# Two changes to a one-core block: score products split over the two halves of the array's rows, and expert matmuls in three fp32r passes

### What does this kernel compute?

```python
h = _layernorm(x) * (1 + ca) + sa
q, k, v = h @ Wq.T, h @ Wk.T, h @ Wv.T      # 32 maps of D = 8, 16 key maps, 8 value heads of 16
scores = einsum('bhtd,bhsd->bhts', q * SCALING, k) + causal_mask
probs = softmax(scores)                     # per map, 512 x 512
aw = probs[:, :, 0] - lam_full * probs[:, :, 1]
attn = einsum('bhts,bhse->bhte', aw, v)
attn = attn * rsqrt(mean(attn * attn) + EPS) * g * (1 - LAMBDA_INIT)
x = x + ga * (attn @ Wo.T)
h = _layernorm(x) * (1 + cb) + sb
shared = (silu(h @ sw1.T) * (h @ sw3.T)) @ sw2.T          # hidden width 341
gates = top-2 of softmax(h @ wr.T) over 8 experts, made to sum to 1
routed = sum over e of gates[e] * ((silu(h @ ew1[e].T) * (h @ ew3[e].T)) @ ew2[e].T)
x = x + gb * (shared + routed)
```

### What was edited?

Attention: six of the nine products of parts are kept (48 rows instead of 72), stored once per product to HBM; key map 0 with its two query maps lies in partitions 0 to 50, key map 1 with its two in partitions 64 to 114, and matmuls on the two halves are issued in turn, into different PSUM banks. The order of the exponentials follows that. Two of the small VectorE operations per group, the difference and the square, and the scaling by 1/VD move to GpSimd; the sum of the squares stays on VectorE. Experts: weights, rows and hidden values are each split into a rounded part and a rest of type fp32r, and each product is made of three matmuls (high by high, high by low, low by high). The shared expert's weights are split during attention, the eight routed experts' during the first nine shared tiles (ScalarE rounds, VectorE subtracts). The width of 341 is padded to 342.

```diff
+PAIRS = [(0, 1), (0, 0), (0, 2), (1, 0), (1, 1), (2, 0)]
+Q_AT = {i: [n for n, p in enumerate(PAIRS) if p[0] == i] for i in range(NPART)}
+K_AT = {j: [n for n, p in enumerate(PAIRS) if p[1] == j] for j in range(NPART)}
+QKROWS = len(PAIRS) * D
 QKMROWS = QKROWS + NPART
+HALF = P // 2
+ORDER = [0, 2, 1, 3]
...
-UPC = 2 * KT * HID
+HIDP = HID + 1
+UPC = 2 * KT * HIDP
...
-NSTORE = 3 * NPART
+NSTORE = 3 * len(PAIRS)
+NLOAD = 4
...
-        w_shared = sb("w_shared", [P, WC], f32)
+        raw_shared = ctx.enter_context(ExitStack())
+        w_raw_shared = sb("w_raw_shared", [P, WC], f32, raw_shared)
+        raw_shared.close()
+        w_shared_lo = sb("w_shared_lo", [P, WC], f32r)
+        w_shared_hi = sb("w_shared_hi", [P, WC], f32r)
...
-        w_all = sb("w_all", [P, NEXP * WC], f32, ffn)
-        hid = sb("hid", [P, NHC, P], f32, ffn)
+        w_all_hi = sb("w_all_hi", [P, NEXP * WC], f32r, ffn)
+        raw_experts = ffn.enter_context(ExitStack())
+        w_raw = sb("w_raw", [P, NEXP * WC], f32, raw_experts)
+        raw_experts.close()
+        w_all_lo = sb("w_all_lo", [P, NEXP * WC], f32r, ffn)
+        hid_hi = sb("hid_hi", [P, NHC, P], f32r, ffn)
+        hid_lo = sb("hid_lo", [P, NHC, P], f32r, ffn)
...
-        q_x = [sb(f"q_x{u}", [QKMROWS, GM, T], bf16, early) for u in range(UNROLL)]
-        k_x = [sb(f"k_x{u}", [QKMROWS, 2, T], bf16, early) for u in range(UNROLL)]
+        q_x = [sb(f"q_x{u}", [P, 2, T], bf16, early) for u in range(UNROLL)]
+        k_x = [sb(f"k_x{u}", [P, T], bf16, early) for u in range(UNROLL)]
...
+        def piece(e, p, part):
+
+            at = max(e - 1, 0) * WC + p * UPC // 2
+            rows, cols = (slice(0, P), slice(at, at + UPC // 2)) if p < 2 else (slice(0, HC), slice(at, at + NHC * E))
+            return (((w_raw_shared, w_shared_hi, w_shared_lo) if e == 0 else (w_raw, w_all_hi, w_all_lo))[part])[rows, cols]
...
                 sp.wait_ge(part3, b + 1)
                 for t in range(2):
+                    rows = q_parts[b * KVH + 4 * t:b * KVH + 4 * t + 4].rearrange("g r c t -> g r (c t)")
                     for i in range(NPART):
-                        sp.dma_start(q_parts[b * KVH + 4 * t:b * KVH + 4 * t + 4, :, i].rearrange("g d c t -> g d (c t)"),
-                                     qk_part[b % 2][:, t, i, :]).then_inc(stored[b], 16)
+                        for n in Q_AT[i]:
+                            sp.dma_start(rows[:, n * D:(n + 1) * D], qk_part[b % 2][:, t, i, :]).then_inc(stored[b], 16)
+                rows = k_parts[b * KVH:(b + 1) * KVH].rearrange("g r c t -> g r (c t)")
                 for j in range(NPART):
-                    sp.dma_start(k_parts[b * KVH:(b + 1) * KVH, j].rearrange("g d c t -> g d (c t)"),
-                                 qk_part[b % 2][:, 2, j, :]).then_inc(stored[b], 16)
+                    for n in K_AT[j]:
+                        sp.dma_start(rows[:, n * D:(n + 1) * D], qk_part[b % 2][:, 2, j, :]).then_inc(stored[b], 16)
             def load(g, u):
-                sp.dma_start(q_x[u][0:QKROWS], q_parts[ds(g, 1)].rearrange("g d i c t -> (g d i) (c t)")
-                             .unsqueeze(0).broadcast_to([NPART, D * NPART, GM * T])).then_inc(qk_in[u], 16)
-                sp.dma_start(k_x[u][0:QKROWS], k_parts[ds(g, 1)].rearrange("g j d c t -> (g j d) (c t)")
-                             .unsqueeze(1).broadcast_to([NPART * D, NPART, 2 * T])).then_inc(qk_in[u], 16)
+                for h in range(2):
+                    sp.dma_start(q_x[u][h * HALF:h * HALF + QKROWS], q_parts[g, :, 2 * h:2 * h + 2]).then_inc(qk_in[u], 16)
+                    sp.dma_start(k_x[u][h * HALF:h * HALF + QKROWS], k_parts[g, :, h]).then_inc(qk_in[u], 16)
             def send_max(g, u, par):
                 sp.wait_ge(max_copied, g + 1)
-                sp.dma_start(q_x[u][QKROWS:QKMROWS], max_T[par][:, :]).then_inc(max_in[u], 16)
+                for h in range(2):
+                    sp.dma_start(q_x[u][h * HALF + QKROWS:h * HALF + QKMROWS], max_T[par][h * NPART * 2:(h + 1) * NPART * 2]
+                                 ).then_inc(max_in[u], 16)
...
+            def square_heads(g):
+
+                w = o_w[:, :, :, :, :].rearrange("p n h s e -> p (n h) s e")
+                pool.wait_ge(heads_read, g + 1)
+                if g:
+                    pool.wait_ge(normed, g)
+                pool.tensor_tensor(o_d[:, :, :, :].rearrange("p n h e -> p (n h) e"), w[:, :, 0, :], w[:, :, 1, :], ALU.add
+                                   ).then_inc(differed, 1)
+                pool.wait_ge(differed, g + 1)
+                pool.tensor_tensor(o_sq[:, :, :, :], o_d[:, :, :, :], o_d[:, :, :, :], ALU.mult).then_inc(square, 1)
+
             def scale_heads(g):
-
-                pool.wait_ge(square, g + 1)
-                pool.tensor_tensor(o_ss[:, :, :], o_ss[:, :, :], minus_half[:, :, 0:2], ALU.pow).then_inc(rooted, 1)
-                pool.wait_ge(rooted, g + 1)
+                pool.wait_ge(summed, g + 1)
+                own.link(pool.tensor_scalar(o_ss[:, :, :], o_ss[:, :, :], 1.0 / VD, EPS, ALU.mult, ALU.add))
+                own.link(pool.tensor_tensor(o_ss[:, :, :], o_ss[:, :, :], minus_half[:, :, 0:2], ALU.pow))
                 pool.tensor_tensor(attn[:, :, ds(g * 2 * VD, 2 * VD)].rearrange("p n (h e) -> p n h e", e=VD),
                                    o_d[:, :, :, :], o_ss[:, :, :].unsqueeze(3).broadcast_to([P, NB, 2, VD]),
                                    ALU.mult).then_inc(normed, 1)
-
...
+            def low_weights(p):
+
+                pool.wait_ge(w_hi_ready, p + 1)
+                pool.tensor_tensor(piece(0, p, 2), piece(0, p, 0), piece(0, p, 1).bitcast(f32), ALU.subtract
+                                   ).then_inc(w_lo_ready, 1)
+
+            def turn(g, u):
+                if u == 1 and 2 <= g // UNROLL <= PIECES + 1:
+                    low_weights(g // UNROLL - 2)
+                if g >= 2:
+                    square_heads(g - 2)
+                cut_future(g, u)
+                if g >= 2:
+                    scale_heads(g - 2)
+
...
+            def round_weights(e, p):
+
+                act.wait_ge(w_in[e], weights_count(e))
+                act.activation(piece(e, p, 1), piece(e, p, 0), ACT.Copy).then_inc(w_hi_ready, 1)
+
...
+                if u == 3 and 1 <= n <= PIECES:
+                    round_weights(0, n - 1)
...
-            def keep_turned(i):
+            def round_rows(i):
                 act.wait_ge(rows_t, i + 1)
                 if i >= 2:
                     act.wait_ge(v3_mm, i - 1)
-                act.activation(hT2[i % 2][:, :, :], bank(0, slice(0, KT * P)).rearrange("p (k t) -> p k t", t=P),
-                               ACT.Copy).then_inc(hT2_done, 1)
+                act.activation(hT_hi[i % 2][:, :, :], bank(0, slice(0, KT * P)).rearrange("p (k t) -> p k t", t=P),
+                               ACT.Copy).then_inc(hT_hi_done, 1)
...
+            def round_hidden(i):
                 act.wait_ge(hh_t, i + 1)
                 if i:
                     act.wait_ge(y_mm, i)
-                act.activation(hid[0:HC, :, :], ps[0:HC, 3, 0:NHC * P].rearrange("p (c t) -> p c t", t=P),
-                               ACT.Copy).then_inc(hid_done, 1)
+                act.activation(hid_hi[0:HC, :, :], ps[0:HC, 3, 0:NHC * P].rearrange("p (c t) -> p c t", t=P),
+                               ACT.Copy).then_inc(hid_hi_done, 1)
...
+                if i == 0:
+
+                    for b in range(B):
+                        act.wait_ge(h2_kept[b], 16)
+                if i < NEXP:
+                    for p in range(PIECES):
+                        round_weights(NEXP - i, p)
...
-                maps = range(GM) if k < 2 else range(2 * (k % 2), 2 * (k % 2) + 2)
-                each = (1, 2, 1, 1)[n] if n else 4
+                each = 2 if k < 2 else 1
                 cols = (n + 1) * P
-                for m, c in enumerate(maps):
-                    o = ps[:, pair(k) + m // each, (m % each) * cols:(m % each + 1) * cols]
-                    mm(o, q_x[u][0:QKROWS, c, n * P:(n + 1) * P], k_x[u][0:QKROWS, c // 2, 0:cols],
-                       m % each == 0, False)
-                for h in range(len(maps) // each):
+                for m in range(each):
+                    c = m if k < 2 else k % 2
+                    for h in range(2):
+                        mm(ps[:, pair(k) + h, m * cols:(m + 1) * cols],
+                           q_x[u][h * HALF:h * HALF + QKROWS, c, n * P:(n + 1) * P],
+                           k_x[u][h * HALF:h * HALF + QKROWS, 0:cols], m == 0, False)
+                for h in range(2):
                     o = ps[:, pair(k) + h, 0:each * cols].rearrange("p (m s) -> p m s", m=each)[:, :, n * P:cols]
                     last = mm(o, ident_b[:, :], mask_ts[:, :].unsqueeze(1).broadcast_to([P, each, P]), False, True)
...
             def scores(k, u):
                 o = bank(ring(f"S{k}"))
```

(155 more changed lines are left out.)

53 lines of the change are left out of this document (21 added, 32 removed).

### What did one profiled run look like?

One profiled execution on the slowest core, in us unless ns is written; L12 is line 12 of the kernel. 1 busy time (PEld: TensorE's weight loads), 2 busy tenths in 40 slices (PEclk: granted clock), 3 DMA queues, 4 the chain that ended last, 5 costly groups with the idle time before them and its releaser, 6 DMA issues.

```text
span 710.6 us, 11839 instructions
## 1 busy us (share of the span) xinstructions
PE 625.3 (88%) x4125; PEld 386.0 (54%) x4125; DVE 435.6 (61%) x995; ACT 320.5 (45%) x590; POOL 270.7 (38%) x421
## 2 busy tenths in 40 slices
PE   2793767999999999999999876498999999999992
PEld 2451332544545544454454466376777677777772
DVE  5552852889898888888887668637222232223326
ACT  0351033777777777777777511132222232223230
POOL 5200010555555555555555630011334444444422
PEclk9997655999999999999999988599999999999997
DMA  9034281111111111111110069920112222223229
GB/s 299 13 115 160 79 235 43 53 53 51 51 52 45 50 45 50 51 53 52 53 53 2 2 152 269 216 39 9 44 54 94 89 92 89 92 89 104 86 72 303
DMA packets 56410, 63.13 MB, mean 89 GB/s; under 512 B 15316, under 2 KB 47452, under 8 KB 56353
## 3 DMA queue, kind: packets, MB, share of 16 engines
q1 hardware_dynamic: 47840, 43.43, 21.6%
q0 software_dynamic: 4992, 14.47, 6.6%
q10 hardware_dynamic: 3520, 4.49, 1.8%
HBM read 46.73 MB, written 16.15 MB: 88 GB/s over the span
## 4 chain that ended last, share of the span: by engine, by line
PE 71%; DVE 15%; DMA 6%; SPq 4%; issue 2%; ACT 1%; POOL 1%; DVEq 0%; ACTq 0%; POOLq 0%
PE ps L839 48%; PE ps L890 11%; DVE mx L1241 5%; PE ps L1068 2%; PE ps L896 2%; PE ps L1046 2%; DMA k_parts<-qk_part 1%; PE ps L863 1%; DVE xn L1160 1%; DMA gb_bc<-mod_rows 1%; SPq L348 1%; DVE bst L1136 1%; DMA q_x<-max_T 1%; DVE xn L1152 1%; DVE xn L1156 1%
## 5 line engine op out<-in xcount | busy, mean ns | idle before, releaser
L637 ACT ACTIVATE probs<-ps 128x512 f32<-128x512 f32 x320 | 185.8, 595 | 88.4 <-PE ps L839 79.0
L1241 DVE TENSOR_REDUCE mx<-ps 128x4 f32<-128x512 f32 (+2 forms) x192 | 192.1, 1041 | 44.4 <-PE ps L839 44.4
L839 PE MATMUL ps<-q_x,k_x 75*128 75x384 bf16 (+3 forms) x512 | 120.0, 309 | 11.3 <-DMA q_x<-max_T 10.4
L839 PE MATMUL ps<-k_x,q_x 72*128 72x384 bf16 (+3 forms) x512 | 107.2, 313 | 3.4 <-DVE mx L1241 1.2
L839 PE MATMUL ps<-w_all,hT 128*128 x312 | 96.2, 450 | 0.0
L890 PE MATMUL ps<-probs,v_all 128*32 128x512 f32 (+3 forms) x1024 | 90.1, 449 | 0.0
L508 POOL TENSOR_TENSOR o_ss<-o_ss,minus_half 128x8 f32<-128x8 f32 x32 | 52.5, 1641 | 79.8 <-DVE o_ss L1279 79.8
L502 POOL TENSOR_SCALAR_AFFINE_SELECT probs<-probs 128x512 f32<-128x512 f32 x128 | 78.7, 625 | 0.0
L724 ACT ACTIVATE sil<-ps 128x341 f32<-128x341 f32 x55 | 25.1, 457 | 105.3 <-PE ps L839 105.3
L559 POOL DMA_INDIRECT y_rows<-y_sb,to_row x39 | 39.0, 1001 | 82.3 <-DVE y_sb L1448 82.3
L839 PEld LDWEIGHTS ps<-q_x,k_x 75*128 75x128 bf16 x512 | 39.8, 99 | 54.0 <-ACT probs L637 32.5
(11 more groups left out here) (167 smaller groups left out, 794.0 us busy)
## 6 DMA issues: line engine op xcount, KB each, us to landing
q_x<-q_parts SPq DMA_DIRECT2D x32, 288.0 KB
k_x<-k_parts SPq DMA_DIRECT2D x32, 144.0 KB
y_in<-y_rows SPq DMA_DIRECT2D x8, 512.0 KB, 7.4
w_all<-wff_in SPq DMA_DIRECT2D x13, 256.0 KB
q_parts<-qk_part SPq DMA_DIRECT2D x24, 128.0 KB
w_all<-wff_in SPq DMA_DIRECT2D x8, 336.0 KB
x_sb<-x_in SPq DMA_DIRECT2D x4, 512.0 KB, 7.2
h_rows<-gb_bc SPq DMA_DIRECT2D x4, 512.0 KB, 6.3
```

What stands on the lines that cost most here:

```text
L637: act.activation(probs[par][:, k, :], bank(ring(f"S{k}")), ACT.Exp).then_inc(exp_done, 1)
L839: return pe.matmul(o, lhsT, rhs, start=start, stop=stop, skip_group_check=True)
L1241: return dve.tensor_reduce(mx[:, n, c], src, AX.X, ALU.max).then_inc(max_done, 1)
```

### How long did it take before?

| what | before |
|---|---|
| time, median of three | 710.96 us |
| profiled execution: its own time, its span | 712.41 us, 710.6 us |
| TensorE matmuls busy | 625.3 us (88%) x4125 |
| TensorE weight loads busy | 386.0 us (54%) |
| VectorE busy | 435.6 us (61%) |
| ScalarE busy | 320.5 us (45%) |
| GpSimd busy | 270.7 us (38%) |
| 130 to 250 us (attention): PE, DVE, ACT, POOL busy of 120 us | 119.14, 106.72, 90.04, 63.22 |
| 560 to 700 us (routed tiles): PE, DVE, ACT, POOL busy of 140 us | 136.81, 42.83, 39.47, 59.47 |
| granted TensorE clock in those two stretches | 1.00, 1.00 |

### What happened to the run time?

Change in run time: +7.0%.

The changed kernel takes 766.55 us (median of four, 757.84 to 770.7) where the kernel before takes 710.92 us in the same comparison: 1.070 times as long, with an interval of 1.065 to 1.076. Two of the four runs (770.36 and 770.7 us) fell in a slower state, and the ratio goes by the other two, 757.84 and 762.74 us, about 760 us on average. The profiled execution took 762.74 us, its span is 761.0 us. TensorE's matmuls are busy 609.2 us of it instead of 625.3, and its granted clock has a mean of 0.88 instead of 0.93.

What follows compares the result with a forecast made beforehand. The prediction took TensorE and VectorE together to bound attention and TensorE alone the routed tiles. From 711 us: minus 28 (attention), minus 32 (tiles), plus 8 (weight splitting), plus 17 (prologue) gave 676 us, range 650 to 706.

Steps and rivals of the forecast that it cites:

- The way to slower that I had named: Whole kernel: fp32r as costly as fp32, attention gaining a third, prologue paid in full, about 730 us; slower had chance 0.11.
- the prologue as priced: Before attention: 18 stores a batch instead of nine, 0.6 to 0.95 us each on SyncE, and doubled loads, plus 17 us.
- Start: Prologue: the first row of maxima goes out behind all stores and loads, and attention starts behind that, plus 17 us.
- Attention: Some 30 attention groups: 8.3 us a group instead of 9.25, 0.95 us less each, minus 28 us.
- VectorE's relief: Attention: difference, square and scaling leave VectorE, about 0.75 us a group with 0.15 us of gaps between them.
- the sum of TensorE: Attention: row scores stream 5,120 columns a group, their halving worth about 1 us of TensorE; transposed scores gain less.
- the 8.3 forecast: Attention: expected 8.3 us a group, with VectorE's reductions setting a floor near 8 us.
- Routed tiles: Expert tiles: 0.75 us less a tile counted over 43 tiles, minus 32 us.
- One pass for an fp32r matmul: Expert tiles: if one pass each and weight loads hide, twelve passes replace sixteen and nine replace twelve, 0.97 us less.
- the 0.75 us counted: Expert tiles: the saving taken per tile, over 43 tiles, out of a possible 0.97 us.
- TensorE alone binds: Routed tiles: TensorE alone sets the pace, so fewer passes shorten each tile, 0.75 us counted.
- Splitting weights beside the first shared tiles: First nine shared tiles: splitting takes some 2.5 us of VectorE each, tiles grow about 1 us apiece, plus 8 us.

### Why was the prediction wrong?

I predicted 676 us, in a range of 650 to 706, faster with a chance of 0.87; the change made the kernel slower, 766.55 us against 710.92. The way to slower that I had named, about 730 us, was fp32r matmuls as dear as fp32 ones, an attention tied to the reductions and exponentials, and the prologue as priced. It is not what happened: the fp32r matmuls ran as fast as counted, and TensorE, not VectorE or ScalarE, set attention's pace.

**The main cause is the layout of the stores in HBM.** The new tensors put the six products outside the eight dimensions, so that a store of q writes four long pieces instead of 32 short ones. Such a store ran at 98 GB/s with the DMA engines busy for about a quarter of their time and took up to 1.28 us instead of 0.63, and attention can't start before the last of them has landed: the first exponential came at 134.7 us instead of 90.5. With the products inside each dimension, all stores and bytes kept, it came at 95.7 us, and the kernel took 723.2 us. With each part stored once, in the layout of before, the kernel took 709.96 us beside 710.69 for the kernel before.

The sum, term by term:

- *Start, forecast plus 17 us, measured plus 44.* I priced a store at the 0.6 to 0.95 us that SyncE's queue showed before and doubled the number. The failed step is that price. It held for a store written in 32 pieces, where one follows the other every 0.64 us and the DMA engines are nearly idle in between. I kept it for a store written in four pieces, where the queue waits for the transfers ahead and a store took 1.03 to 1.28 us. Issuing half of those stores from a second queue moved the first exponential by 2 us only. The tensor's shape had changed from `(GROUPS, D, NPART, GM, T)` to `(GROUPS, QKROWS, GM, T)`. The doubled count that I had charged with 17 us costs about 10: the first exponential came at 95.7 us with all stores in short pieces and at 85.6 us with each part stored once. That last time is 4.9 us earlier than before the change; the nine stores of the second batch took 5.9 us there and 9.3 us in the kernel before, and no run says why.
- *Attention, forecast minus 28 us, measured plus 5.* That pairs run side by side was right (0.39 us for two matmuls of 512 columns, 0.60 before), and so was VectorE's relief. The failed step is the sum of TensorE: halving the columns was counted as 1 us, without the two changes between 64-row and 128-row matmuls at each of six masks. They cost about 0.10 us each, 1.2 us a group by that estimate, and the group stayed at 9.22 us, where it had been 9.25. With the masks in 64-row halves as well, it took 8.43 us, close to the 8.3 forecast. The plus of 5 us is at the first groups, and goes with TensorE's clock. Once the second group's scores could start, TensorE worked without a pause at a granted clock of 0.50, the lower of its two levels (1.2 GHz), for 9 us in the kernel before (111.4 to 120.4 us) and for 20 us in the changed one (157.2 to 177.0), and only then at 1.00. With half of the stores issued from a second queue, which leaves attention as it is, this took 7 us and the 32 groups 308.4 us instead of 313.9. What made it longer or shorter is open.
- *Routed tiles, forecast minus 32 us with the last shared ones, measured minus 11 over the 39 routed.* One pass for an fp32r matmul was right: 342 columns every 0.158 us. TensorE alone would take 3.5 us a tile, 0.64 us less than before and near the 0.75 us counted. The failed step is "TensorE alone binds": at 3.5 us a tile the loop from a scaled result through GpSimd's sending and fetching back to the transposition, 7.7 us for two tiles, became longer than TensorE's two tiles. It could not bind before, at 4.15 us a tile. With the fetch issued ahead of the send the tiles took 3.52 us.
- *Splitting weights beside the first shared tiles, forecast plus 8 us, measured plus 9.9.* The size was right, and VectorE's subtractions, 2.4 us a tile, are in the chain there. The granted clock of that stretch was also lower, 0.84 instead of 0.96, and no run tells the two apart.
- *Between attention and the tiles*, 3.4 us more that no run took apart.

With the short pieces, the masks in halves and the fetch ahead of the send together, the kernel takes 678.2 us, 33 us less than before. So most of the gains that the forecast counted were there to be had; each was taken back by a cost beside it that I had not looked for. That this is so near the 676 us forecast is in part luck: the start costs 7 us more than before instead of 17, attention gains 21 us instead of 28, and the tiles behind the splitting gain 27 instead of 32.

### What carries over to other kernels?

Read the shape of both sides of a transfer, not only its bytes and its number: moving one dimension outward in an HBM tensor, with the same bytes, made a store twice as slow and cost 39 us of the start here. When matmuls on half of the array's rows are run side by side, look at what stands between them: a matmul on all rows in each gap gave the whole gain back (9.22 us a group, 9.25 before), and the same work cut to the halves' shape kept it. When the engine that bounds a loop gets faster, add up the longest round trip through the other engines and compare it with the new pace, before counting the gain.

### What did the runs show of the hardware that I had not expected?

- A duration on a DMA queue in the trace can be waiting: the same store of q took 0.64 us of SyncE's queue when written in 32 short pieces, 1.28 us in four long ones, and about 1.7 us in four long ones with a second queue beside it. It can also be the pace of issue: with the short pieces the engines moved peaks of about 350 GB/s and were nearly idle between them.
- Going from 64-row to 128-row matmuls or back cost about 0.10 us a time at a granted clock of 1.00; 24 masks of 64 rows a group took less of TensorE's time than 12 of 128 rows did between 64-row matmuls.
- Weight loads of fp32r are recorded with 189 ns each, yet matmuls, each with a load of its own, followed each other every 158 ns at 342 columns and about 120 ns at 256 (nine in 1.07 us); the recorded duration of a load is not the pace that it forces.
